# The inverse transform's matrix: a later place for its load on the queue and for its split on ScalarE

## The chip, the cores and the metric

The kernel runs on all 8 cores of one Trainium2 chip, each core on one image of the batch, with no exchange between cores. A time is the device time of the slowest core in microseconds (us). A core has TensorE (PE; its weight loads are listed apart as PEld), VectorE (DVE), ScalarE (ACT), GpSimd (POOL) and SyncE (SP), which here only issues DMAs. A core's data moves on 16 DMA engines.

## The reference, cut to what matters

```
x = x + attention(gn(x))          # layer 0: 12 heads over 1024 tokens, then a projection
v = gn(x)                         # layer 1, per image [768, 32, 32]: 8 blocks of 96 channels
xf = rfft2(v, norm='ortho')       # per channel 32 x 17 complex frequencies
h  = xf * w1 + b1                 # complex 96 x 96 matrix product per block and frequency
h  = h * (sqrt(|h|^2 + 1e-8) > 0.01)
yf = h * w2 + b2                  # second complex matrix product
x  = x + irfft2(yf, norm='ortho')
```

Each transform is a product with a constant matrix that comes as an input: `df` forward, `di` inverse. In the whole kernel a factor of a matrix product is split in two float32r parts, a high one (a copy that rounds) and a low one (the rest), and three products of parts are added.

## The kernel before

The attention, its projection and the projection's epilogue take the time up to about 530 us of the span. What follows is `filter_stage`, layer 1. It works in two turns of four blocks of 96 channels (384 channels a turn). All engines walk one list, `ORDER`, of steps written `what block.item`; each engine executes its own part of a step, strictly in this order. A capital letter is work of this turn, a small one work of the turn before. The steps are:

- G: group statistics (first turn only). N: normalisation of the next turn's channels (DVE) and their folding (POOL). T: the turning of these channels by TensorE.
- F: forward transform of a block (PE), high part by ACT, low part by DVE.
- A: first layer (PE), bias and square by ACT. M: the mask (DVE, two instructions). H: the two parts of the masked values (ACT, then DVE).
- B: second layer of a block in five items (PE), its two parts by ACT and DVE into `f_y`.
- D: one of three parts of the inverse matrix. ACT copies a third of `f_late` to the high half of `f_di` (`split_inverse`, L1293), POOL then makes the low half (L1426).
- I: inverse transform (PE). The first one waits until POOL has made all three low parts (L1202).
- E: ACT, DVE and POOL add the inverse transform to x.

So block numbers count from 0: B2 is the second layer of the third block. Parts of a step that wait keep everything behind them on their engine waiting.

SP issues the DMAs of the stage in a fixed order of its own. `load_w1` brings a block's first-layer weights (96 x 2 runs of 1152 bytes) and its bias, `load_w2` its second-layer weights (97 x 2 runs of 1536 bytes; the 97th row is the bias). The inverse matrix is one load of 128 rows of 9216 bytes into `f_late` (L1114); the ACT part of each D waits for all of it (L1292). All these are issued by SP, so they go by one hardware queue.

Of the kernel before, what the change touches and what calls it, by code (L numbers as in the profile page):

```python
# [69 lines left out]
def after(turn, per_turn, k):  # L70

    return turn * per_turn + (per_turn + k + 1)


def f(ap):
    return ap.bitcast(F32)
# [948 lines left out]
def filter_stage(nc, block, sem, mem, att, ident, same, df, di_in, b1, w_scr, flt, out):  # L1025
# [14 lines left out]
    with ExitStack() as ctx:  # L1040
# [11 lines left out]
        raw = late[:, :].rearrange("p (c n) -> p c n", c=KCH)  # L1052
# [7 lines left out]
        c_loaded, c_hi, c_lo, ones_set = sem("f_c_loaded"), sem("f_c_hi"), sem("f_c_lo"), sem("f_ones_set")  # L1060
# [13 lines left out]


        ORDER = [(w[0], int(w[1]), int(w[3])) for w in """
            G1.0 F0.0 F0.1 G2.0 i2.0 G3.0 F0.2 F0.3 e2.0 i2.1 e2.1 A0.0 G4.0 G5.0 G6.0 F1.0 G7.0 F1.1 N0.0 A0.1 M0.0 D0.0
            F1.2 A0.2 F1.3 N0.1 H0.0 A0.3 M0.1 D0.1 A1.0 F2.0 F2.1 H0.1 A1.1 N0.2 A1.2 F2.2 F2.3 D0.2 B0.0 A1.3 M1.0 B0.1
            B0.2 H1.0 M1.1 F3.0 A2.0 B0.3 B0.4 H1.1 A2.1 F3.1 M2.0 A2.2 A2.3 B1.0 B1.1 M2.1 F3.2 B1.2 H2.0 F3.3 B1.3 A3.0
            B1.4 H2.1 A3.1 T0.0 T0.1 A3.2 B2.0 A3.3 M3.0 B2.1 T0.2 T0.3 B2.2 M3.1 I0.0 H3.0 B2.3 B2.4 H3.1 I0.1 E0.0 B3.0  # L1080
            T0.4 B3.1 T0.5 E0.1 B3.2 T0.6 I1.0 T0.7 E1.0 B3.3 B3.4 I1.1 E1.1
            """.split()]

# [4 lines left out]
        @block.sync  # L1088
        def _(sp):
            def load_w1(k, j):  # L1090
                sp.wait_ge(a_out, after(k - 1, FI, 4 * j + 3))
                blk = k * QB + j
                dst = f(wt[0:BS, j, :]).rearrange("p (a n) -> p a n", a=2)[:, :, 0:W1C]
                sp.dma_start(dst, w_scr[blk, 0:BS, :].rearrange("p (a n) -> p a n", a=2)[:, :, 0:W1C]).then_inc(w1_loaded[j], 16)
                sp.dma_start(bt[:, j, :], b1[blk]).then_inc(w1_loaded[j], 16)

            def load_w2(k, j):
                sp.wait_ge(b_mm, after(k - 1, BI, BN * j + BN - 1))
                dst = f(wt[:, j, :]).rearrange("p (a n) -> p a n", a=2)[:, :, W1C:FW]
                sp.dma_start(dst, w_scr[k * QB + j].rearrange("p (a n) -> p a n", a=2)[:, :, W1C:FW]).then_inc(w2_loaded[j], 16)  # L1100

            def store(k, t):
                for q, added in ((0, add_top), (1, add_low)):
                    sp.wait_ge(added, 2 * (k * QT + t) + 2)
                    rows = slice((k * QT + t) * P, (k * QT + t + 1) * P)
                    sp.dma_start(out[rows, q * HALF:(q + 1) * HALF], x1[:, k * QT + t, q * HALF:(q + 1) * HALF]).then_inc(stored, 16)

            sp.wait_ge(att.ol_done, PROJECT_ITEMS)
            load_w1(0, 0)
            load_w1(0, 1)  # L1110
            load_w2(0, 0)
            sp.wait_ge(flt.p_mm_done, PROJECT_ITEMS)
            sp.wait_ge(flt.d_lo, 2 * QTILES)
            sp.dma_start(raw, di_in).then_inc(c_loaded, 16)  # L1114
            for j in range(2, QB):
                load_w1(0, j)
                load_w2(0, j - 1)
            load_w2(0, QB - 1)
            for k in range(TURNS):
                if k + 1 < TURNS:  # L1120
                    for j in range(QB):
                        load_w1(k + 1, j)
                    for j in range(QB - 1):
                        load_w2(k + 1, j)
                store(k, 0)
                if k + 1 < TURNS:
                    load_w2(k + 1, QB - 1)
                store(k, 1)
                store(k, 2)
            sp.wait_ge(stored, 16 * TURNS * 2 * QT)  # L1130
# [429 lines left out]
```

## Time and profile before

| what | value |
| --- | --- |
| median of 3 runs (lowest to highest) | 671.72 us (670.51 to 673.96) |
| profiled execution: span of its slowest core, core 0 | 664.3 us |
| spans of the other cores | 660.6 to 663.9 us |
| median less profiled span (what lies around the span, and run to run) | 7.4 us |
| PE busy | 619.5 us (93% of the span) |
| DVE, ACT, POOL busy | 446.7, 385.7, 133.7 us |
| DMA of SP's queue | 73.14 MB, 42.4% of 16 engines' span |

The page of the profile cuts the span in 40 slices of 16.6 us and gives each engine's busy share in tenths. PE stands at 9 in nearly all slices; in the three slices from 531 to 581 us, where the filter stage begins, it reads 6, 6, 7, and in the last slice 6. The profiled execution has no time of its own besides its span; the timed runs are longer than the span by the 7.4 us of the table, and a change of the span is taken to be a change of the time.

### The profile page before, as it was taken

The numbers are of one execution on the slowest core, as the hardware profiler recorded it, in microseconds if no ns is written. First come the engines' busy times: TensorE is split into PE (matmuls) and PEld (weight loads), VectorE is DVE, ScalarE is ACT, GpSimd is POOL, SyncE is SP. The second block draws the span as 40 slices with busy tenths as digits, with TensorE's granted clock in tenths as the row PEclk, the third lists the DMA queues.
The fourth block names the chain that finished last, engine by engine and source line by source line (L and its number), as shares of the span: only waits on it lengthen the run. The fifth ranks groups of instructions, "written<-read, shape, count | busy, mean of one in ns | idle before, by whom it ended". The sixth has DMA issues, their size and how long they took to land.

```text
span 664.3 us, 8861 instructions; the slowest of 8 cores (660.6 to 664.3 us)
## 1 busy us (share of the span) xinstructions
PE 619.5 (93%) x3244; PEld 487.6 (73%) x3244; DVE 446.7 (67%) x613; ACT 385.7 (58%) x597; POOL 133.7 (20%) x151
## 2 busy tenths in 40 slices
PE   0899999999999999999999999999989866799996
PEld 0788999777776666666666666677768656799985
DVE  3873332543367787878878878885766856986775
ACT  1352221223378888888898898898720226574861
POOL 4410000000030202202202100000554035614015
PEclk9999999999999999999999999999998897899999
DMA  8346998353369185476468358000350041020122
GB/s 236 128 125 199 257 298 244 130 175 127 118 168 245 18 176 137 68 164 151 83 136 175 98 87 174 18 17 17 89 186 1 4 121 38 24 74 26 56 81 96
DMA packets 73930, 79.13 MB, mean 119 GB/s; under 512 B 34412, under 2 KB 56700, under 8 KB 73760
## 3 DMA queue, kind: packets, MB, share of 16 engines
q1 hardware_dynamic: 72016, 73.14, 42.4%
q0 software_dynamic: 1872, 5.43, 3.1%
q8 instruction: 26, 0.43, 0.3%
q14 instruction: 16, 0.13, 0.1%
HBM read 52.26 MB, written 26.29 MB: 118 GB/s over the span
## 4 chain that ended last, share of the span: by engine, by line
PE 82%; DVE 7%; DMA 4%; ACT 2%; POOL 2%; issue 1%; SPq 1%; POOLq 0%; ACTq 0%
PE a_ps L540 15%; PE a_ps L655 9%; PE a_ps L543 8%; PE a_ps L230 7%; PE a_ps L231 7%; PE a_ps L656 7%; PE a_ps L657 7%; PE a_ps_m L190 6%; PE f_ps_i L1212 4%; PE f_ps_b L1193 3%; DMA f_late<-in_di 3%; PE p_ps L993 3%; PE f_ps_a L1175 2%; PE f_ps_f L1157 2%; POOL p_wl L907 2%; DMA x<-in_same 2%
## 5 line engine op out<-in xcount | busy, mean ns | idle before, releaser
L219 DVE TENSOR_REDUCE a_mx<-a_ps_m 128x1 fp32r<-128x1024 f32 x96 | 117.4, 1223 | 47.0 <-PE a_ps_m L190 47.0
L258 DVE TENSOR_TENSOR a_pl<-x,xt 128x1024 fp32r<-128x1024 f32 x96 | 119.2, 1242 | 13.6 <-ACT xt L249 13.6
L241 ACT ACTIVATE x<-a_ps 128x1024 f32<-128x1024 f32 x96 | 98.0, 1021 | 30.6 <-PE a_ps L231 27.5
L249 ACT ACTIVATE xt<-x 128x1024 fp32r<-128x1024 f32 x96 | 101.8, 1060 | 2.8
L540 PE MATMUL a_ps<-vd,xt 128*128 128x512 f32 x288 | 91.5, 399 | 0.1
L655 PE MATMUL a_ps<-xt,vd 128*128 128x512 f32 x192 | 84.7, 441 | 0.2 <-ACT x L277 0.2
L656 PE MATMUL a_ps<-a_pl,vd 128*128 128x512 f32 x192 | 75.9, 395 | 0.0
L231 PE MATMUL a_ps<-a_q,a_k 128*128 128x512 f32 x192 | 75.9, 395 | 0.0
L230 PE MATMUL a_ps<-a_q,a_k 128*128 128x512 f32 x192 | 75.8, 395 | 0.0
L657 PE MATMUL a_ps<-xt,vd 128*128 128x512 f32 x192 | 75.4, 393 | 0.0
L540 PEld LDWEIGHTS a_ps<-vd,xt 128*128 128x128 f32 x288 | 53.5, 190 | 14.1 <-issue 3.6
L540 PE MATMUL a_ps<-rb,xt 128*128 128x512 f32 x144 | 56.5, 393 | 0.0
L449 ACT ACTIVATE x<-a_ps,q_bias 128x512 fp32r<-128x512 f32 x24 | 16.4, 688 | 67.1 <-PE a_ps L540 67.1
L655 PEld LDWEIGHTS a_ps<-xt,vd 128*128 128x128 f32 x192 | 35.9, 187 | 26.1 <-issue 20.8
L543 PE MATMUL a_ps<-xt,vd 128*128 128x256 f32 x288 | 51.9, 283 | 0.0
L519 DVE SCALAR_TENSOR_TENSOR x<-a_ps,q_bias,x 128x512 fp32r<-128x512 f32 x24 | 17.8, 750 | 50.3 <-ACT x L449 50.3
L190 PE MATMUL a_ps_m<-a_k,a_q 64*128 64x512 f32 x192 | 47.9, 496 | 0.0
L543 PEld LDWEIGHTS a_ps<-xt,vd 128*128 128x128 f32 x288 | 45.0, 192 | 0.1
L190 PEld LDWEIGHTS a_ps_m<-a_k,a_q 64*128 64x128 f32 x192 | 17.8, 183 | 34.5 <-issue 34.4
L657 PEld LDWEIGHTS a_ps<-xt,vd 128*128 128x128 f32 x192 | 36.0, 188 | 8.6
L230 PEld LDWEIGHTS a_ps<-a_q,a_k 128*128 128x128 f32 x192 | 36.1, 188 | 8.1
L231 PEld LDWEIGHTS a_ps<-a_q,a_k 128*128 128x128 f32 x192 | 36.0, 187 | 7.9
(168 smaller groups left out, 1072.2 us busy)
## 6 DMA issues: line engine op xcount, KB each, us to landing
qk_scr<-x SPq DMA_DIRECT2D x24, 512.0 KB, 3.0
a_q<-qk_scr SPq DMA_DIRECT2D x36, 256.0 KB, 7.8
a_k<-qk_scr SPq DMA_DIRECT2D x36, 256.0 KB, 7.5
wp<-in_L_conv_w_qkv SPq DMA_DIRECT2D x9, 768.0 KB, 8.4
v_scr<-x SPq DMA_DIRECT2D x24, 256.0 KB, 5.5
vd<-v_scr SPq DMA_DIRECT2D x12, 512.0 KB, 10.0
w_scr<-xt POOLq DMA_DIRECT2D x8, 509.2 KB, 6.2
o_raw<-in_x SPq DMA_DIRECT2D x6, 512.0 KB, 12.1
```

Source lines behind the costliest of these rows:

```text
L190: mm = pe.matmul(att.ps_m[:, hs], att.q1[rows, r, c * P:(c + 1) * P], k[rows, r, hs], start=True, stop=True)
L219: dve.reduce_max(att.mx[:, r, c:c + 1], att.ps_m[:, :], axis=AX.X).then_inc(att.max_read, 1)
L230: pe.matmul(att.ps_s[:, s % RS, h], att.k1[:, r, c * P:(c + 1) * P], att.q1[:, r, h], start=True, stop=False)
L231: mm = pe.matmul(att.ps_s[:, s % RS, h], att.k2[:, r, c * P:(c + 1) * P], att.q2[:, r, h], start=False, stop=True)
L241: act.activation(att.prob[:, s % RP, :], att.ps_s[:, s % RS, :], ACT.Exp, scale=1 / math.sqrt(D)).then_inc(att.exp_done, 1)
L249: act.activation(att.ph[:, s % RP, :], att.prob[:, s % RP, :], ACT.Copy).then_inc(att.hi_done, 1)
L258: dve.tensor_tensor(att.pl[:, w, :], att.prob[:, w, :], f(att.ph[:, w, :]), ALU.subtract).then_inc(att.lo_done, 1)
L540: mm = pe.matmul(ps[:, r, :], ww[:, w, t, m * P:(m + 1) * P], xx[:, t, a, :], start=first, stop=last)
L543: mm = pe.matmul(ps[:, r, 0:CW], xx[:, t, h, n:n + P], ww[:, w, t, :], start=first, stop=last)
L655: pe.matmul(ps_o[:, h], vo, ph[:, w, h], start=(c == 0), stop=False)
L656: pe.matmul(ps_o[:, h], vo, pl[:, w, h], start=False, stop=False)
L657: pe.matmul(ps_o[:, h], vz, ph[:, w, h], start=False, stop=(c == NT - 1)).then_inc(pv_done, 1)
```

## The change

The load of the inverse matrix is issued after all weight loads of the first turn instead of after the first three, and the three D steps stand around B2.0 of the first turn instead of among the first two blocks' first layers.

```
@@ ORDER @@
-            G1.0 F0.0 F0.1 ... F1.1 N0.0 A0.1 M0.0 D0.0
-            F1.2 A0.2 F1.3 N0.1 H0.0 A0.3 M0.1 D0.1 A1.0 ... F2.2 F2.3 D0.2 B0.0 A1.3 M1.0 B0.1
+            G1.0 F0.0 F0.1 ... F1.1 N0.0 A0.1 M0.0
+            F1.2 A0.2 F1.3 N0.1 H0.0 A0.3 M0.1 A1.0 ... F2.2 F2.3 B0.0 A1.3 M1.0 B0.1
...
-            B1.4 H2.1 A3.1 T0.0 T0.1 A3.2 B2.0 A3.3 ...
+            B1.4 D0.0 H2.1 A3.1 T0.0 D0.1 T0.1 A3.2 B2.0 D0.2 A3.3 ...
@@ sync @@
             sp.wait_ge(flt.d_lo, 2 * QTILES)
-            sp.dma_start(raw, di_in).then_inc(c_loaded, 16)
             for j in range(2, QB):
                 load_w1(0, j)
                 load_w2(0, j - 1)
             load_w2(0, QB - 1)
+            sp.dma_start(raw, di_in).then_inc(c_loaded, 16)
```

On SP the start of the filter stage now reads as follows. `f_late<-in_di` is the inverse matrix, `96x2x288` a first-layer weight load, `97x2x384` a second-layer one, `f_b` the bias.

```order
 L1095 DMA f_b<-in_L_conv_b 96x2
 L1100 DMA f_w<-w_scr 97x2x384 [waits f_b_mm]
-L1114 DMA f_late<-in_di 128x2304 [waits p_d_lo,p_mm_done]
-L1094 DMA f_w<-w_scr 96x2x288 [waits f_a_out]
+L1094 DMA f_w<-w_scr 96x2x288 [waits f_a_out,p_d_lo,p_mm_done]
 L1095 DMA f_b<-in_L_conv_b 96x2
 L1100 DMA f_w<-w_scr 97x2x384 [waits f_b_mm]
...
 L1095 DMA f_b<-in_L_conv_b 96x2
 L1100 DMA f_w<-w_scr 97x2x384 [waits f_b_mm] x2
+L1118 DMA f_late<-in_di 128x2304
 L1094 DMA f_w<-w_scr 96x2x288 [waits f_a_out]
 L1095 DMA f_b<-in_L_conv_b 96x2
```

The inverse matrix's load moves behind three more second-layer weight loads and two more first-layer ones; the waits that stood on it are now on the first-layer load that comes in its place.

On ACT, before, the first D (`f_di<-f_late`) stands behind the first block's second A (`f_hf<-f_ps_a,f_b`, and its square `f_sq`), ahead of F1.2 (`f_xf`), H0.0 (`f_hh`) and all that follows:

```order
L1259 ACTIVATE f_hf<-f_ps_a,f_b 96x272 [waits f_a_mm]
L1263 ACTIVATE f_sq<-f_hf 96x544 [waits f_mag_done,f_a_out]
L1293 ACTIVATE f_di<-f_late 128x768 [waits f_c_loaded]
L1248 ACTIVATE f_xf<-f_ps_f 96x2x144 [waits f_f_mm]
L1259 ACTIVATE f_hf<-f_ps_a,f_b 96x272 [waits f_a_mm,f_h_lo]
L1248 ACTIVATE f_xf<-f_ps_f 96x2x128 [waits f_f_mm]
L1269 ACTIVATE f_hh<-f_hf 96x2x272 [waits f_b_mm,f_mag_done]
```

Changed, these rows follow on each other without the D, and the first D stands behind B1.4 (`f_y<-f_ps_b`), ahead of H2.1 (`f_hh`) and A3.1; T0.0 and T0.1 are the two `xt<-f_ps_f`, and the `f_y` between the second and the third D is B2.0:

```order
L1279 ACTIVATE f_y<-f_ps_b 128x2x96 [waits f_b_mm]
L1293 ACTIVATE f_di<-f_late 128x768 [waits f_c_loaded]
L1269 ACTIVATE f_hh<-f_hf 96x2x272 [waits f_b_mm,f_mag_done]
L1259 ACTIVATE f_hf<-f_ps_a,f_b 96x272 [waits f_a_mm]
L1263 ACTIVATE f_sq<-f_hf 96x544 [waits f_mag_done,f_a_out]
L829 ACTIVATE xt<-f_ps_f 128x384 [waits f_t_mm,f_f_mm]
L1293 ACTIVATE f_di<-f_late 128x768 [waits f_c_loaded]
L829 ACTIVATE xt<-f_ps_f 128x384 [waits f_t_mm]
L1259 ACTIVATE f_hf<-f_ps_a,f_b 96x272 [waits f_a_mm,f_h_lo]
L1279 ACTIVATE f_y<-f_ps_b 128x2x96 [waits f_b_mm]
L1293 ACTIVATE f_di<-f_late 128x768 [waits f_c_loaded]
L1259 ACTIVATE f_hf<-f_ps_a,f_b 96x272 [waits f_a_mm]
```

The three D keep their work and their wait for the whole load; 41 rows of ACT's list that stood behind the first D now stand ahead of it. On PE, DVE and POOL no instruction changes its place.

## Rows read from the trace of the kernel before

**Rows 1.** Cores: span and mean granted clock of the slowest core.

```profile
core 0: 664.3 us, clock 0.983
```

**Rows 2.** Chain that ended last, 530 to 560 us: start, length, what.

```profile
533.29 18.52 DMA f_late<-in_di
```

**Rows 3.** Timeline of ACT: start, length, line, operation [idle before it].

```profile
539.35 0.66 ACT L1263 ACTIVATE f_sq<-f_hf 96x544 f32<-96x544 f32 x1
551.83 0.84 ACT L1293 ACTIVATE f_di<-f_late 128x768 fp32r<-128x768 f32 x1 [11.82 <-DMA f_late<-in_di]
552.58 0.39 ACT L1248 ACTIVATE f_xf<-f_ps_f 96x288 fp32r<-96x288 f32 x1
```

**Rows 4.** Timeline of PE, behind the idle stretch.

```profile
553.49 1.65 PE L1175 MATMUL f_ps_a<-f_xf,f_w 96*96 96x272 f32 x6 [11.67 <-DVE f_xf L1332]
```

**Rows 5.** Windows: length, busy by engine, granted clock, DMA share, GB/s.

```profile
539.00:545.00 6.00, 2.81 (x23) 2.56 (x21) 3.65 (x3) 0.97 (x2) 5.07 (x5) 1.00 0.81 238
545.00:551.00 6.00, 0.00 (x0) 0.00 (x0) 0.00 (x0) 0.00 (x0) 0.85 (x2) 0.65 0.07 27
553.50:557.00 3.50, 3.50 (x15) 3.50 (x16) 3.32 (x5) 3.19 (x7) 2.13 (x2) 0.50 0.07 25
557.00:562.00 5.00, 5.00 (x40) 4.75 (x40) 4.97 (x7) 3.58 (x9) 4.84 (x5) 1.00 0.22 65
559.00:582.00 23.00, 19.28 (x138) 17.96 (x138) 20.94 (x35) 14.76 (x40) 16.25 (x13) 0.93 0.07 25
593.00:640.00 47.00, 46.47 (x372) 44.65 (x371) 34.89 (x81) 31.07 (x81) 10.66 (x6) 1.00 0.16 57
```

**Rows 6.** DMA issues, 529 to 535 us: count, KB each, median us to landing.

```profile
f_late<-in_di SPq DMA_DIRECT2D x1, 1152.0 KB, 18.5
...
f_w<-w_scr SPq DMA_DIRECT2D x1, 291.0 KB
```

**Rows 7.** Timeline of SP: start and length of each issue.

```profile
532.49 0.69 SPq L1100 DMA_DIRECT2D f_w<-w_scr  x1
533.29 5.73 SPq L1114 DMA_DIRECT2D f_late<-in_di  x1
...
542.12 14.28 SPq L1094 DMA_DIRECT2D f_w<-w_scr  x1
...
557.81 12.03 SPq L1100 DMA_DIRECT2D f_w<-w_scr  x2
569.88 12.39 SPq L1094 DMA_DIRECT2D f_w<-w_scr  x1
```

**Rows 8.** Timeline of ACT: B1.4, H2.1 and B2.0.

```profile
581.66 0.33 ACT L1279 ACTIVATE f_y<-f_ps_b 128x192 fp32r<-128x192 f32 x1
581.89 0.65 ACT L1269 ACTIVATE f_hh<-f_hf 96x544 fp32r<-96x544 f32 x1
...
584.62 0.33 ACT L1279 ACTIVATE f_y<-f_ps_b 128x192 fp32r<-128x192 f32 x1
```

**Rows 9.** POOL: low parts of the inverse matrix, ns min/median/max.

```profile
L1426 POOL TENSOR_TENSOR f_di<-f_late,f_di x3: 2012/2306/2317, 568.9 to 573.5; 128x768 fp32r<-128x768 f32 x3
```

**Rows 10.** Timeline of PE: B2.0, first inverse, B3.0.

```profile
583.62 0.81 PE L1193 MATMUL f_ps_b<-f_w,f_hh 97*128 97x192 f32 x6
...
586.98 2.34 PE L1212 MATMUL f_ps_i<-f_di,f_y 128*128 128x256 f32 x15
...
592.66 0.59 PE L1193 MATMUL f_ps_b<-f_w,f_hh 97*128 97x192 f32 x4
```

**Rows 11.** Timeline of DVE: the mask and a low part, with POOL working or not.

```profile
570.36 1.45 DVE L1348 TENSOR_TENSOR f_hh<-f_hf,f_hh 96x544 fp32r<-96x544 f32 x1
...
573.84 2.23 DVE L1342 SCALAR_TENSOR_TENSOR f_hf<-f_sq,f_hf 96x544 f32<-96x544 f32 x1
...
576.99 0.72 DVE L1342 SCALAR_TENSOR_TENSOR f_hf<-f_sq,f_hf 96x544 f32<-96x544 f32 x1
...
579.44 0.72 DVE L1348 TENSOR_TENSOR f_hh<-f_hf,f_hh 96x544 fp32r<-96x544 f32 x1
```

More of the change, by code:

```diff
@@ L1076, in filter_stage @@
         ORDER = [(w[0], int(w[1]), int(w[3])) for w in """
-            G1.0 F0.0 F0.1 G2.0 i2.0 G3.0 F0.2 F0.3 e2.0 i2.1 e2.1 A0.0 G4.0 G5.0 G6.0 F1.0 G7.0 F1.1 N0.0 A0.1 M0.0 D0.0
-            F1.2 A0.2 F1.3 N0.1 H0.0 A0.3 M0.1 D0.1 A1.0 F2.0 F2.1 H0.1 A1.1 N0.2 A1.2 F2.2 F2.3 D0.2 B0.0 A1.3 M1.0 B0.1
+            G1.0 F0.0 F0.1 G2.0 i2.0 G3.0 F0.2 F0.3 e2.0 i2.1 e2.1 A0.0 G4.0 G5.0 G6.0 F1.0 G7.0 F1.1 N0.0 A0.1 M0.0
+            F1.2 A0.2 F1.3 N0.1 H0.0 A0.3 M0.1 A1.0 F2.0 F2.1 H0.1 A1.1 N0.2 A1.2 F2.2 F2.3 B0.0 A1.3 M1.0 B0.1
             B0.2 H1.0 M1.1 F3.0 A2.0 B0.3 B0.4 H1.1 A2.1 F3.1 M2.0 A2.2 A2.3 B1.0 B1.1 M2.1 F3.2 B1.2 H2.0 F3.3 B1.3 A3.0
-            B1.4 H2.1 A3.1 T0.0 T0.1 A3.2 B2.0 A3.3 M3.0 B2.1 T0.2 T0.3 B2.2 M3.1 I0.0 H3.0 B2.3 B2.4 H3.1 I0.1 E0.0 B3.0
+            B1.4 D0.0 H2.1 A3.1 T0.0 D0.1 T0.1 A3.2 B2.0 D0.2 A3.3 M3.0 B2.1 T0.2 T0.3 B2.2 M3.1 I0.0 H3.0 B2.3 B2.4 H3.1 I0.1 E0.0 B3.0
             T0.4 B3.1 T0.5 E0.1 B3.2 T0.6 I1.0 T0.7 E1.0 B3.3 B3.4 I1.1 E1.1
```

## The prediction

> **What bounds the kernel now.** I read the cores first: core 0 is the slowest, with 664.3 us at a mean clock of 0.983, and the rest of the argument is made in its trace [rows 1]. Next the chain that ended last: around the change one link stands out, 18.52 us of DMA, from the issue of the inverse matrix's load at 533.29 to its landing at 551.8 [rows 2]. The timeline of ACT shows what it does: ACT ends a square at 540.0, then stands 11.82 us before the first D, whose wait for the load holds back everything behind it [rows 3]. TensorE idles 11.67 us until 553.49 because it needs what ACT has in its queue [rows 4]. From 593 to 640 it is busy 46.47 of 47 us at full clock [rows 5], so a delay that reaches it there reaches the end.
>
> So removing the wait looks like a gain of up to 11.8 us. Whether it goes is decided by when the load lands in its new place, and for that one has to know why 1152 KB took 18.5 us [rows 6]. The windows say it. From 539 to 545 the DMA share is 0.81 and 238 GB/s; from 545 to 551 it is 0.07 at 27 GB/s, and again 0.07 at 25 GB/s from 553.5 to 557 and over all of 559 to 582 [rows 5]. A share of 0.07 is 1.1 of 16 DMA engines. What one engine carries there must be the second-layer weights: nothing else of size is under way from 559 to 582, and a load of 291 KB (298,000 bytes) [rows 6] at 25 GB/s takes 11.9 us. SP agrees: behind two such loads in a row its issues stand still 12 us at a time (557.81 + 12.03, then 569.88 + 12.39), so it is let go at 569.84 and 582.27, 12.43 us apart, and before that at 556.40, 13.44 earlier [rows 7]. I conclude that each second-layer load runs on one and the same engine, one behind another, and that a load spread over all 16 engines puts its last sixteenth behind whatever waits there. The inverse matrix had one such load ahead of it (issued at 532.49 [rows 7]): 15 engines finish by about 545, the sixteenth drains the weights first, and the landing comes at 551.8.
>
> **The change part by part.**
>
> *The load.* It is now behind four of these weight loads instead of one. The first still starts at 532.49, nothing ahead of it changes. Three more at 12.43 us put the landing at 551.8 + 37.3 = 589.1. From below: three at 11.9 give 587.5. From above: three at 13.44, the longest distance between two releases of SP, give 592.1. I take 589.1, as the period 12.43 stands in the rows of two loads in a row and includes the small shares of other loads. SP's own standstill moves the issue to about 577 (it now stands where the issue let go at 582.27 was, five us earlier because the second weight load no longer waits for the matrix's share); the sixteenth on the busy engine still ends last. The other weights come earlier: the second such load no longer has the matrix ahead of it. What stands behind the matrix on SP are the second turn's weights and the output stores; they are issued a few us later at most, while what uses them shifts by as much, so neither is late by it.
>
> *The ACT steps that move away from the front.* The stall at 540 goes, and with it two more D of 0.84 us [rows 3]. ACT, PE and DVE run up to B1.4 earlier by at most about 15 us: 11.8 and 1.7, and some from the clock. In the trace the granted clock was 0.50 (1.2 GHz) in the 3.5 us after PE resumed [rows 5]; that stretch is spared here. ACT ended B1.4 at 582.0 [rows 8] and now comes to the first D between 566 and 570, the second-layer weights of block 1 landing near 561 (551.8, less the matrix's share of 72 KB at 25 GB/s, 2.9 us, plus 12.4). This saving is worth nothing if the load lands at 589.1: ACT then stands there some 20 us, and behind it wait H2.1, A3.1 and with them B2.0 of PE.
>
> *The ACT steps in their new place.* H2.1, which started at 581.89 [rows 8], now follows the first D: 589.1 + 0.75 = 589.85, 8.0 us later than before. From H2.1 to the end of B2.0's part ACT needed 581.89 to 584.95 [rows 8], 3.06 us, and that is just what stands between the first and the third D, with the second among it: the third starts at 589.85 + 3.06 + 0.75 = 593.7 and ends at 594.5.
>
> *POOL's low parts.* Before, they were long done when the first inverse began at 586.98. Now each starts when its D ends or when POOL is free: 2.31 us each (2.01 at least) [rows 9]. First 589.9 to 592.2; second from about 592.6 (its D follows H2.1, A3.1 and T0.0) to 594.9; third 594.9 to 597.2. The first inverse can start at 597.4 instead of 586.98 [rows 10]: +10.4. With 2.01 each it is 596.6 and +9.8.
>
> *PE's own work ahead of the first inverse.* B2.0 waits for H2.1's low part: 589.85 + 0.65 on ACT, 0.72 on DVE, 0.2 to start, so 591.4. From B2.0 to the first inverse took 583.62 to 586.98, 3.36 us at full clock [rows 10]. PE comes out of some 20 us of idling, so I give it 3.5 us at 0.50, as after the old stall: half of 3.5 is work done, 1.6 are left, ready at 596.5. POOL's 597.2 ends later and hides this.
>
> By the row on DVE beside POOL, low parts of H took 1.45 instead of 0.72 us while POOL worked [rows 11]; that makes PE ready at 597.2, level with POOL, and adds nothing. In the Trainium skill, SBUF — State Buffer, "SBUF: two separate sides", a VectorE instruction with two SBUF inputs and a GpSimd instruction that reads SBUF lock each other out for the whole instruction. By that H2.1's low part would wait out all of the first POOL part, until 592.2, PE would be ready at 598.2 and the time would be 683.1; the rows, with less than a whole POOL part added, speak for the smaller price.
>
> *To the end.* From the first inverse on PE has almost no gaps to absorb a delay [rows 5], so the 10.4 us go through. Sum: 664.3 + 10.4 = 674.7 us of span, and 671.72 + 10.4 = 682.1 us as time: the profiled span and the median of the runs shown stand 7.4 apart, taken as unchanged. With the landing at 587.5 and short POOL parts it is +8.2, 679.9; with the landing at 592.1 it is +13.4, 685.1. That is the forecast's own range.
>
> **The rivals.**
>
> *A. The load is early enough (faster).* If the new place on SP does not hold the last sixteenth, because the second-layer weights do not share one engine or the shares run side by side, the load is in before ACT comes to the first D at 566 or later, and nothing waits. Then the fourth weight load still bounds B3.0: it lands about 589.1 less the matrix's share, 3 us, so 586, against 592.66 where B3.0 started [rows 10]: 6.6 us gained, 665.1. For it speaks only that one load's tail may have other causes; against it, that the 0.07 share goes on for 23 us in which the matrix is no longer under way. It decides from a landing before about 570. 6%. In the Trainium skill, DMA: Bandwidth & Descriptors, "Why a DMA increments its semaphore by 16 and not by 1", a hardware-queue DMA runs on as many engines as the largest number up to 16 that divides its slowest dimension, 97 rows being prime running on one. By this rule A cannot be, since all four loads go to the one engine; the trace's 25 GB/s agrees.
>
> *B. The load is late by its issue alone.* SP issues it near 577 and its share does not wait behind the fourth weight load; then it lands some 6 to 9 us after issue (238 GB/s for most of 1.18 MB, 5 us, and the end), 583 to 585, four to six us earlier than forecast: 676 to 678, at best 675. Against it: the old load's last share ended 7 us behind the other fifteen. 9%.
>
> *C. Later than forecast.* POOL's third part runs beside M3.0 on DVE. The mask's second instruction took 2.23 us beside POOL and 0.72 alone [rows 11]: 1.5 more, and I allow as much again for its first; B2.1 and B2.2's low parts, M3.1 and H3.1 follow on DVE, and B3.0 waits for H3.1. If all of 3.0 stands on that path, the time is 682.1 + 3.0 = 685.1, and more with a late landing. Between it and the forecast stand PE's I0.0 and I0.1. 10%.
>
> **How the numbers follow.** Forecast 75%, A 6%, B 9%, C 10%. About 0.5%, 3.4 us, is what a measurement of this kernel can tell from no change. Faster by over that, below 668.4: all of A, 6%. Within it, up to 675.1: the best end of B and an early landing of the forecast, 5%. Slower: 89%. The range is the forecast's, carried down over most of B to 676 and up over C to 687.
>
> **What would show it.** The timeline of SP should have the load issued near 577 and the tile `f_late` landing near 589, with windows of 0.07 and 25 GB/s from the mid 540s almost to it. ACT should stand about 20 us before the first D, no longer at 540. PE should run through 541 to 553, idle from about 570 to 591, and resume at 0.50. The first inverse should start near 597, released by POOL's third low part, and B3.0 near 603. If the load lands before 580, or ACT does not wait at the first D, the one-engine reading is wrong and so is the sign. If POOL's parts are not what I0.0 waits for, only the size is.

## The result, and the profile after

The changed kernel takes 690.62 us, median of 4 runs (687.89 to 692.78); the kernel before, run beside it, 671.12 (670.18 to 673.96, also 4). The ratio is 1.029, with a 95% interval of 1.0264 to 1.0317: 19.5 us slower, where 10.4 were forecast. Executions in which one die took over 1% longer than the other at a lower clock, or which took over 1.5% more than the fastest of their kernel, are left out of every ratio and median here and in what follows. The profiled execution of the changed kernel took 691.8 us.

The cores: span and mean granted clock, and the medians of the two dies.

```profile
core 0: 678.4 us, clock 0.963
core 1: 676.4 us, clock 0.967
core 2: 690.0 us, clock 0.945
core 3: 683.3 us, clock 0.961
...
core 6: 686.8 us, clock 0.950
...
die 0 (median of its cores): 680.9 us, clock 0.962
die 1 (median of its cores): 679.2 us, clock 0.967
```

Before, the slowest core stood at 664.3 [rows 1] and the fastest at 660.6. Now there are 13.7 us between core 4 (676.3) and core 2, both dies are nearly alike, and two cores, 2 and 6, stand out by a low clock. So there are two things to explain: why a usual core is slower by some 14 us, and why two of them are slower again. Core 0, on which the prediction was worked out, grew by 14.1.

Timeline of ACT on core 2, around the first D: start, length, line, operation [idle before it <- what released it].

```profile
573.68 0.31 ACT L1279 ACTIVATE f_y<-f_ps_b 128x192 fp32r<-128x192 f32 x1
595.07 0.84 ACT L1293 ACTIVATE f_di<-f_late 128x768 fp32r<-128x768 f32 x1 [21.08 <-DMA f_late<-in_di]
595.82 0.64 ACT L1269 ACTIVATE f_hh<-f_hf 96x544 fp32r<-96x544 f32 x1
```

The 11.82 us stall at 540 [rows 3] is gone, and one of 21.08 has come in its place, behind B1.4 and ahead of H2.1. SP's issues on the same core tell why:

```profile
536.74 0.69 SPq L1100 DMA_DIRECT2D f_w<-w_scr  x1
...
545.71 11.56 SPq L1094 DMA_DIRECT2D f_w<-w_scr  x1
...
558.30 12.06 SPq L1100 DMA_DIRECT2D f_w<-w_scr  x2
570.40 12.43 SPq L1118 DMA_DIRECT2D f_late<-in_di  x1
```

The first second-layer load starts at 536.74 (before: 532.49 on core 0 [rows 7]); from there on SP is held for 11.6 to 12.4 us behind each of these loads, and the matrix, the last in the row, lands at 595.0. That is 58.3 us after the first of the four, against 19.3 before, when one was ahead: 39.0 for three, 13.0 each.

The chain that ended last does not name that load at all. It reads, for the 40 us ahead of B2.0 (start, length, what):

```profile
558.30 19.82 DMA f_w<-w_scr
578.12 20.36 issue
```

PE's wait in B2.0 is for H2.1's low part, and H2.1 itself is late only because it stands behind the first D in ACT's queue; the chain has no entry for that and calls it "issue". One has to go to ACT's timeline to see the load.

What POOL does from there, and the first instruction of DVE behind the landing, H2.1's low part:

```profile
595.99 1.80 POOL L1426 TENSOR_TENSOR f_di<-f_late,f_di 128x768 fp32r<-128x768 f32 x1 [31.26 <-ACT f_di L1293]
598.71 1.82 POOL L1426 TENSOR_TENSOR f_di<-f_late,f_di 128x768 fp32r<-128x768 f32 x1 [0.91 <-ACT f_di L1293]
601.22 2.36 POOL L1426 TENSOR_TENSOR f_di<-f_late,f_di 128x768 fp32r<-128x768 f32 x1 [0.69 <-ACT f_di L1293]
```

```profile
596.49 1.88 DVE L1348 TENSOR_TENSOR f_hh<-f_hf,f_hh 96x544 fp32r<-96x544 f32 x1 [22.12 <-ACT f_hh L1269]
```

And PE, from B2.0 (`f_ps_b`) to the first inverse (`f_ps_i`) and B3.0:

```profile
598.48 1.56 PE L1193 MATMUL f_ps_b<-f_w,f_hh 97*128 97x192 f32 x6 [22.91 <-issue]
...
604.93 4.05 PE L1212 MATMUL f_ps_i<-f_di,f_y 128*128 128x256 f32 x15
...
615.13 1.22 PE L1193 MATMUL f_ps_b<-f_w,f_hh 97*128 97x192 f32 x5
```

POOL's third part ends at 603.6 and the first inverse starts 1.3 us later: it is not POOL that it waits for. PE goes from 598.48 to 604.93 without a gap, and takes 6.45 us for what took 3.36 before [rows 10]. The inverse itself takes 4.05 instead of 2.34. The windows show why: length, busy time by engine, granted clock, DMA share, GB/s; the first four of core 2, then two of core 0.

```profile
575.00:598.00 23.00, 0.57 (x5) 0.32 (x3) 1.51 (x1) 2.90 (x6) 1.80 (x1) 0.56 0.34 96
598.50:605.00 6.50, 6.50 (x31) 6.50 (x32) 3.77 (x8) 4.40 (x10) 4.18 (x2) 0.50 0.15 37
605.00:622.00 17.00, 17.00 (x76) 16.02 (x75) 9.20 (x23) 6.46 (x19) 2.85 (x2) 0.50 0.07 22
622.00:680.00 58.00, 57.34 (x449) 54.27 (x447) 41.44 (x100) 34.32 (x91) 13.15 (x8) 1.00 0.14 52
```

```profile
594.30:601.40 7.10, 7.10 (x33) 7.10 (x34) 3.80 (x8) 4.82 (x12) 4.18 (x2) 0.50 0.14 34
601.40:618.00 16.60, 16.60 (x131) 15.41 (x129) 14.13 (x35) 8.42 (x25) 6.21 (x4) 1.00 0.07 25
```

PE idled 22.91 us and the granted clock fell from 1.00 to 0.50 (from 2.4 to 1.2 GHz). On core 0 it came back 7.1 us after PE resumed. On core 2 it stayed at 0.50 for another 17 us in which PE was busy 17.00 of 17.00, 23.6 us in all; the first inverse of core 2 and all that follows until 622 run at half speed, 76 matmuls in 17.00 us against 131 in 16.60 on core 0.

What this costs can be read on every core by one subtraction, from the start of the first inverse to the end of the span:

| core | first inverse starts | span | from there to the end |
| --- | --- | --- | --- |
| before, 0 | 586.98 | 664.3 | 77.3 |
| 0 | 600.74 | 678.4 | 77.7 |
| 1 | 598.91 | 676.4 | 77.5 |
| 3 | 605.57 | 683.3 | 77.7 |
| 4 | 598.27 | 676.3 | 78.0 |
| 5 | 602.18 | 679.8 | 77.6 |
| 7 | 601.30 | 678.6 | 77.3 |
| 2 | 604.93 | 690.0 | 85.1 |
| 6 | 601.83 | 686.8 | 85.0 |

Six cores take what core 0 took before; the two with the late clock take 7.4 us more. The middle column has a second lesson in it: the first inverse starts between 598.3 and 605.6. On seven of the eight cores it starts 9.86 or 9.87 us after the first D (9.66 on core 7), so it moves with the landing, and the landing with the start of the filter stage, which differs by 6 us from core to core (first weight load issued between 527.9 and 534.2). Before, the stage's start spread from 524.9 to 529.5, and the first inverse of seven cores still fell within 2.2 us of each other (584.8 to 587.0; core 6 583.25).

### The profile page after: what moved, and what is told of

Same layout as the page of the kernel before. It is cut to its first block, busy times and chain, and to the rows that moved or that the text cites. A ratio compares the mean times of both kernels' runs of the same rounds, so it can differ in the third digit from the quotient of the medians.

```text
span 690.0 us, 8861 instructions; the slowest of 8 cores (676.3 to 690.0 us)
## 1 busy us (share of the span) xinstructions
PE 634.2 (92%) x3244; PEld 500.9 (73%) x3244; DVE 446.9 (65%) x613; ACT 386.4 (56%) x597; POOL 133.6 (19%) x151
## 4 chain that ended last, share of the span: by engine, by line
PE 82%; DVE 6%; DMA 5%; issue 4%; ACT 1%; POOLq 0%; POOL 0%; SPq 0%; DVEq 0%; ACTq 0%
PE a_ps L540 15%; PE a_ps L655 9%; PE a_ps L543 8%; PE a_ps L230 6%; PE a_ps L231 6%; PE a_ps L656 6%; PE a_ps L657 6%; PE a_ps_m L190 6%; PE f_ps_i L1212 4%; PE f_ps_b L1193 4%; PE p_ps L993 3%; DMA f_w<-w_scr 3%; PE f_ps_f L1157 2%; PE f_ps_a L1175 2%; DMA x<-in_same 1%
## 5 line engine op out<-in xcount | busy, mean ns | idle before, releaser
L540 PE MATMUL a_ps<-vd,xt 128*128 128x512 f32 x288 | 93.3, 406 | 1.2 <-POOL rb L349 1.2
L1193 PE MATMUL f_ps_b<-f_w,f_hh 97*128 97x192 f32 (+1 forms) x240 | 38.1, 309 | 24.2 <-issue 23.4
L1193 PEld LDWEIGHTS f_ps_b<-f_w,f_hh 97*128 97x128 f32 (+1 forms) x240 | 35.0, 223 | 26.0 <-issue 23.8
```

The costliest lines, as they stand in the source:

```text
L540: mm = pe.matmul(ps[:, r, :], ww[:, w, t, m * P:(m + 1) * P], xx[:, t, a, :], start=first, stop=last)
L1193: mm = pe.matmul(ps_b[:, i % 2, 0:2 * BS], hh[0:rows, a, s, B_COL[n]:B_COL[n] + P], w[0:rows, c, W1C + s * 2 * BS:W1C + (s + 1) * 2 * BS], ...
```

## The experiments

### Which half of the change costs: the load or the D

Two kernels put one half back each. The first is the kernel before with the load alone moved, the D still at 540:

```
-            sp.dma_start(raw, di_in).then_inc(c_loaded, 16)
             for j in range(2, QB):
...
             load_w2(0, QB - 1)
+            sp.dma_start(raw, di_in).then_inc(c_loaded, 16)
```

> The kernel before with the other part alone: the load is behind all weight loads of the first turn, the D stay in front. Theory (queue of one engine): the landing does not depend on where the D stand, so it comes near 590 again; ACT stands from 540 to 590, some 50 us instead of 11.8, all but two blocks' work waits behind it: 671 + 38 = 709 us, and up to 10 more where a core's clock comes back late. Rival (the load is late because ACT, at a standstill or not, sets when SP may issue it): landing elsewhere, some us after its issue near 577.

Measured: 709.22 us, ratio 1.056 (1.0459 to 1.0662); 709 was expected. ACT's first D on core 5, the slowest:

```profile
591.48 0.84 ACT L1293 ACTIVATE f_di<-f_late 128x768 fp32r<-128x768 f32 x1 [51.33 <-DMA f_late<-in_di]
```

The load lands 58.7 us after the first second-layer load of this core (issued at 532.77), as in the changed kernel (58.3), although ACT has been waiting for it for 51 us: what makes it late is on the queue and not in what the engines do. The other half is the changed order with the load in its old place:

```
             sp.wait_ge(flt.d_lo, 2 * QTILES)
+            sp.dma_start(raw, di_in).then_inc(c_loaded, 16)
             for j in range(2, QB):
...
             load_w2(0, QB - 1)
-            sp.dma_start(raw, di_in).then_inc(c_loaded, 16)
```

> The changed kernel with one part undone: the load is back at its old place on SP, the three D stay next to B2.0. Theory (one DMA engine carries each second-layer weight load, and a load's last sixteenth queues behind them): the load lands near 552 on core 0, long before ACT comes to the first D near 574, so ACT does not wait there and not at 540 either. The weights are then what comes last: B1.0 waits for the second weight load (near 565), B2.0 for the third (near 578), B3.0 for the fourth (near 591, against 592.7 where it started before). So little is gained: 667 to 672 us. Rival (the D steps in their new place are what costs, by POOL's parts and the mask beside them): as slow as the changed kernel, above 680.

Measured: 671.31, ratio 1.0009 (0.9971 to 1.0046), no change. ACT waits for the load nowhere; so, with the D in their new place, all of the 19.5 us come from the load's place. But the old stall is gone too, and nothing was gained by that. PE's timeline on core 7, the slowest, says who took it, and a window of that core adds to it:

```profile
564.10 2.84 PE L1193 MATMUL f_ps_b<-f_w,f_hh 97*128 97x192 f32 x12 [3.06 <-DMA f_w<-w_scr]
...
576.82 0.91 PE L1193 MATMUL f_ps_b<-f_w,f_hh 97*128 97x192 f32 x6 [1.61 <-DMA f_w<-w_scr]
...
590.36 0.92 PE L1193 MATMUL f_ps_b<-f_w,f_hh 97*128 97x192 f32 x6 [2.62 <-DMA f_w<-w_scr]
```

```profile
595.00:605.00 10.00, 10.00 (x43) 9.10 (x42) 4.94 (x13) 2.63 (x8) 3.57 (x2) 0.50 0.07 26
```

The second-layer weights themselves, one load every 12 to 13 us, are what PE comes up against when the inverse matrix no longer holds it. And the half clock comes with such short idling too: behind these waits core 7 was at 0.50 from 595 to 605, with PE busy throughout. Cores 3 and 4 of this run stood so from their waits near 577 to 600 and took 85.1 us from the first inverse to the end, as cores 2 and 6 of the changed kernel did, though no load of the matrix was late there.

### A size in between: three weight loads ahead of it

```
                 load_w2(0, j - 1)
-            load_w2(0, QB - 1)
             sp.dma_start(raw, di_in).then_inc(c_loaded, 16)
+            load_w2(0, QB - 1)
             for k in range(TURNS):
```

> The changed kernel with the load one place earlier: behind three second-layer weight loads, ahead of the fourth. Theory: each such load ahead of it puts the landing off by 12.4 us: 552 behind one, 590 behind four, so near 577 here (core 0's time scale); ACT comes to the first D near 570 and waits some 7 us. The first inverse starts near 586, as before, and B3.0 waits for the fourth weight load, which lands near 591. 668 to 676 us, about as before. Rival (what costs is the place of the D, or any place behind other loads): half or more of the 19 us loss, 680 us or more.

Measured: 675.47, ratio 1.0089 (1.0058 to 1.0119). The matrix landed between 573.2 and 578.9, so one weight load fewer is 13.5 us earlier against the first of them (44.8 us after it on core 6, 58.3 in the changed kernel on core 2). ACT on core 6, the slowest, and the clock behind it:

```profile
573.92 0.84 ACT L1293 ACTIVATE f_di<-f_late 128x768 fp32r<-128x768 f32 x1 [7.72 <-DMA f_late<-in_di]
```

```profile
577.00:600.00 23.00, 22.68 (x101) 21.81 (x102) 12.48 (x29) 10.54 (x28) 6.19 (x4) 0.50 0.21 60
```

The load is late by 7.7 instead of 21 us, and still the kernel loses 6 by the medians. The profiled execution is the fastest of the six (670.53), and it shows two late cores: the first inverse starts at 583.0 and 583.8 on cores 2 and 6, earlier than before [rows 10], but they need 85.0 and 84.9 us from there, against 77.3 to 77.9 on the other six. Over all six executions of this kernel the median core is at 664.6 us, that of the kernel before, over 28 executions run beside the kernels of these experiments, at 664.3; the median of the slowest core is 673.7 against 667.7. So a usual core loses nothing by this load, and the time rises all the same, since it is that of the slowest of eight.

### Are the weights what the load waits for?

A weight load has 97 rows. In the Trainium skill, DMA: Bandwidth & Descriptors, "Why a DMA increments its semaphore by 16 and not by 1", the number of engines that share a DMA is the largest up to 16 that divides its slowest dimension; 97 is prime, so one. By this rule 96 rows and the last one apart would free the queue. The edit to the changed kernel:

```
-                dst = f(wt[:, j, :])...
-                sp.dma_start(dst, w_scr[k * QB + j]...).then_inc(w2_loaded[j], 16)
+                for rows in (slice(0, BS), slice(BS, BS + 1)):
+                    dst = f(wt[rows, j, :])...
+                    src = w_scr[k * QB + j, rows, :]...
+                    sp.dma_start(dst, src).then_inc(w2_loaded[j], 16)
...
-                    pe.wait_ge(w2_loaded[j], 16 * (k + 1))
+                    pe.wait_ge(w2_loaded[j], 32 * (k + 1))
```

> The changed kernel, each second-layer weight load issued as two: 96 rows and the one bias row. Theory (97 rows go to one engine): 96 rows go to 16 engines and take some 3 us, the DMA share of 0.07 at 25 GB/s is gone, SP is not held, the load of the inverse matrix lands near 550 instead of 590, ACT waits neither at 540 nor at the first D. Then the 11.8 us stall and the slow clock behind it are saved and the weights are never late: 656 to 663 us. Rival (the share of 0.07 is the tail of something else, or SP's issue is what is slow): no such change, 680 us or more.

Measured: median 663.22, ratio 0.9858 with a wide interval (0.9613 to 1.0104), so it was run again in more rounds:

> The changed kernel with the second-layer weights on 16 engines once more, with more rounds, since three good executions gave no narrow interval. Theory: 659 to 664 us, level with the run whose load is at its old place (660.48) within 0.5%.

Measured: 659.75, ratio 0.9837 (0.9814 to 0.9861), the fastest of all. SP's issue of the matrix on core 7, and windows there:

```profile
543.96 0.45 SPq L1120 DMA_DIRECT2D f_late<-in_di  x1
```

```profile
545.00:551.00 6.00, 4.22 (x32) 3.76 (x31) 5.96 (x7) 2.76 (x7) 5.84 (x6) 1.00 0.80 273
559.00:577.00 18.00, 14.73 (x116) 13.54 (x114) 15.60 (x31) 13.30 (x36) 6.88 (x7) 1.00 0.10 25
562.00:567.00 5.00, 4.13 (x34) 3.91 (x34) 4.44 (x9) 3.26 (x9) 2.01 (x2) 1.00 0.00 0
569.00:570.00 1.00, 1.00 (x11) 1.00 (x11) 0.97 (x3) 0.65 (x3) 0.00 (x0) 1.00 0.64 186
```

All eight transfers of second-layer weights are issued within 7.7 us of each other, SP stands nowhere, and the matrix lands 7.7 us after its issue (7.1 in the run before), 21 us ahead of the first D. The rule and the trace agree: the same place in the queue, behind the same weights, is early once these are spread. The window from 559 to 577 has a mean of 25 GB/s, as the one from 559 to 582 had before [rows 5], but is made otherwise: short bursts (0.64 at 569) and 5 us with nothing at all, where before the share stood at 0.07. A low mean alone does not show a transfer on one engine.

Two more kernels say what of the 11 us is the spread's and what the change's. The spread with the load back in its old place:

> The second-layer weights on 16 engines and the D next to B2.0 as in the run with both, but the load of the inverse matrix at its old place on SP. Theory: with the weights spread nothing holds the load at either place, it lands before 545 and ACT comes to the first D near 570, so the place on SP is worth nothing: 659 to 664 us, as with the load behind the weights (663.45). Rival (the load's 1.2 MB holds up the weights behind it): B1.0 later, 665 us or more.

660.48, ratio 0.9849 (0.9815 to 0.9883): with the weights spread, these runs tell no difference between the load's two places. And the spread alone in the kernel before:

> The kernel before with nothing changed but the second-layer weights on 16 engines: load at its old place, D in front. Theory: the load, issued at 533, lands some 7 us later, near 540 to 541, when ACT comes to the first D at 540; the 11.8 us stall shrinks to 1 us or less, and the gain is that of the spread with the D behind: 659 to 664 us. So neither part of the change is needed once the weights are spread. Rival (the D in front cost ACT and POOL time that the blocks need): 666 us or more, and then the D's new place would be worth something.

662.25, ratio 0.9891 (0.9868 to 0.9913). ACT still waits at 540, on core 6:

```profile
544.34 0.84 ACT L1295 ACTIVATE f_di<-f_late 128x768 fp32r<-128x768 f32 x1 [2.99 <-DMA f_late<-in_di]
```

There the first D wait 3 us instead of 11.8 (1.7 to 4.6 on the eight cores; 1 us or less was expected). That leaves 2.5 us by the medians for the D's new place, run beside each other on one chip, with intervals that do not overlap. The change had a use, but only 2.5 us of it, and only behind another edit that is worth 8.3.

### What makes it 19.5 us and not 10.4: the clock, and the spread of the cores

The changed kernel was run again, beside two kernels that keep PE busy:

> The changed kernel once more, beside the others of this call on one chip. It tells apart what belongs to the change and what to the chip or the execution. Theory: ACT waits some 21 us for the load on every core; TensorE's clock is at 0.50 when work resumes, on most cores for 7 to 8 us and on one to three cores for 20 or more; the slowest core is one of these, and cores without it end 12 to 14 us later than before, counted from the first weight load of the stage. Rival (core 2 of the first profile was late because its stage began late): a slowest core without the long stretch at 0.50.

Measured: 681.41, 687.99 and 689.76; ratio 1.0237 (1.0168 to 1.0306). The profiled execution is the one of 681.41, and its slowest core, again core 2, at 679.6 us:

```profile
595.60:602.60 7.00, 7.00 (x33) 7.00 (x34) 3.80 (x8) 4.72 (x12) 4.19 (x2) 0.50 0.14 36
602.60:620.00 17.40, 17.40 (x135) 16.06 (x135) 14.56 (x36) 8.52 (x25) 7.00 (x4) 1.00 0.07 26
```

Here no core has the long stretch: ACT waits as long (20.55 us), the first inverse starts at 602.03, 77.6 us from the end, and the clock is back 7.0 us after PE resumed on the same core that needed 23.6 in the first profile. For this execution it was the rival that came true: core 2 is the slowest because its stage began last (first second-layer load at 534.47, on the others between 528.0 and 532.6). The other two executions have a slowest core at a mean clock of 0.956 and 0.953, against 0.964 or more on all others of their cores; in the first profile cores 2 and 6 stood out in the same way. No trace of these two is kept, but as far as the clocks tell, the same program lands at 681 or at 690 by whether one of eight cores gets its clock back late.

Then PE was given matmuls to do ahead of B2.0 whose result nothing uses, 72 of them at first:

```
                     forward(k, j, n)
+                if what == "B" and (k, j, n) == (0, 2, 0):
+                    for _ in range(72):
+                        pe.matmul(ps_i[:, 1, :], df[:, 0, 0, 0, 0:P], df[:, 0, 0, 0, 0:512], start=True, stop=True)
                 if what == "A":
```

> The changed kernel with 72 matmuls of 128x512 ahead of B2.0 of the first turn, some 16 us at full clock, into a PSUM bank that nobody reads then; their results are not used. TensorE is so kept busy while ACT waits for the load. Theory (what the forecast missed is the clock: after the idle stretch of 23 us it stays at 0.50 for 7 to 8 us on most cores and for 24 us on some, and the slowest core sets the time): the clock is not lowered, B2.0 to B3.0 run at full rate, the cores lie within 4 us of each other, time 680 to 684 us. Rival (POOL's parts beside DVE, or a slower start of the stage, made the rest): the time stays near 690 us.

This one missed. There is no ratio for it; the profiled execution took 685.72, and the matmuls ran out before the landing. PE on core 3, the slowest:

```profile
592.53 1.57 PE L1193 MATMUL f_ps_b<-f_w,f_hh 97*128 97x192 f32 x6 [6.92 <-issue]
```

It still idled 4.4 to 6.9 us, and the clock fell on all cores. Six of them took 77.3 to 78.0 us from the first inverse to the end; cores 3 and 4 took 84.9 and 85.0 (683.9 - 598.99 and 682.0 - 597.03). The 7.4 us are there again, on other cores and behind 7 us of idling instead of 23.

With 98 matmuls PE is busy until about the landing:

> The changed kernel with 98 instead of 72 matmuls ahead of B2.0, some 22 us, so that TensorE is busy until about the time when B2.0 may start; with 72 it still idled for 5.7 to 6.9 us and the clock fell to 0.50 on every core. Theory (the idle stretch takes the clock, the clock the 2 to 10 us over the forecast): the granted clock stays at 1.00 through B2.0 to B3.0, the cores lie within 5 us of each other, and the slowest ends 10 to 12 us later than before: 680 to 683 us. Rival (the clock is lowered at this place whatever the engine did): 0.50 all the same and 685 us or more.

Measured: 679.39, the median of three, ratio 1.0142 (1.010 to 1.0184). A fourth execution took 689.34: core 1 alone stood at 687.6 at a mean clock of 0.973, the others at 670.6 to 679.0. No trace of it is kept, so these matmuls are not shown to prevent every late core. The windows, PE and POOL on core 4, the slowest of the profiled execution:

```profile
572.00:592.00 20.00, 20.00 (x94) 16.71 (x93) 0.00 (x0) 0.00 (x0) 0.00 (x0) 1.00 0.39 110
592.00:612.00 20.00, 19.27 (x143) 17.44 (x142) 17.63 (x35) 14.50 (x37) 9.23 (x5) 1.00 0.09 26
```

```profile
595.49 0.89 PE L1193 MATMUL f_ps_b<-f_w,f_hh 97*128 97x192 f32 x6 [0.21 <-issue]
...
599.61 2.40 PE L1212 MATMUL f_ps_i<-f_di,f_y 128*128 128x256 f32 x15 [0.52 <-issue]
```

```profile
592.96 1.84 POOL L1429 TENSOR_TENSOR f_di<-f_late,f_di 128x768 fp32r<-128x768 f32 x1 [30.76 <-ACT f_di L1296]
595.68 3.82 POOL L1429 TENSOR_TENSOR f_di<-f_late,f_di 128x768 fp32r<-128x768 f32 x2 [0.88 <-ACT f_di L1296]
```

The clock stays at 1.00 here and on six other cores; on core 0, where PE still idled 1.64 us ahead of B2.0, it stood at 0.50 from 593.5 to 596.9. Now PE idles 0.52 us ahead of the first inverse, which starts at 599.61 when POOL's third part ends (599.5): 7.6 us after the first D, on six of the eight cores. All eight then take 77.3 to 77.5 us to the end. This is the changed kernel with the load as late as in it (ACT waits 20.58 us) and, but for core 0, without the half clock. Its median core stands at 674.8 and its slowest at 677.6 in the median of the three, 10.5 and 9.9 above the kernel before (664.3 and 667.7); the changed kernel's, over all seven executions of the two measurements, stand at 678.1 and 687.7. The half clock on all cores is thus some 3 us (3.3 by these medians, 2.3 by the 9.87 and 7.6 us from the first D to the first inverse), and the late return on some, together with the wider spread of the cores, another 6.8 in the time of the slowest. These runs do not part the two.

## Why the prediction was right in sign and short in size

*The load* held. Landing forecast 589.1 on core 0, measured 590.9. Of the 1.8 us, 0.6 is a later start of the stage on that core; the other 1.2 is the price of three more loads, 38.4 us there (39.0 on core 2) instead of the 37.3 of three times 12.43. The estimate's upper end, 13.44 each, covered it. Rival A is excluded, as the load is late behind the weights as they were and early once these are spread, and B too: the landing is 12.2 us behind the end of SP's issue (570.40 + 12.43 on core 2), not 6 to 9.

*ACT in its new place* held: a wait of "some 20 us" was 18 to 23 on the cores of two profiles.

*POOL's low parts* held in size (1.80 to 2.36 us a part; the third ends 8.5 us after the first D on core 2, 8.1 forecast), and fell as the thing that the first inverse waits for.

*PE's own work ahead of the first inverse* is the step that failed. Two terms in it were too small. The first is B2.0's start, forecast 2.3 us behind the landing and measured 3.4: H2.1's low part on DVE took 1.88 us instead of 0.72 and ended 0.6 after POOL's first part, which ran beside it. In the Trainium skill, SBUF — State Buffer, "SBUF: two separate sides", a VectorE instruction with two SBUF inputs and a GpSimd instruction that reads SBUF lock each other out for the whole instruction; I set that aside for the rows of before [rows 11], and here the trace agrees with the page (1.88 to 1.93 us on all cores of the changed kernel and with PE kept busy). The second is the clock: 3.5 us at 0.50, read from core 0 alone [rows 5]. The other cores of the same trace would have said more. Core 1 before, behind its own stall:

```profile
549.40:554.60 5.20, 5.20 (x23) 5.20 (x24) 5.04 (x6) 3.69 (x9) 3.78 (x3) 0.50 0.22 64
554.70:560.00 5.30, 5.30 (x46) 5.30 (x46) 4.78 (x9) 4.90 (x12) 5.22 (x6) 1.00 0.07 24
```

5.2 us there, and 6.0 to 8.0 now on six cores. At half clock throughout, PE's 3.36 us become 6.45, and the first inverse starts 9.87 us after the first D instead of 8.3: PE's work is not hidden by POOL, POOL is hidden by PE. That is the sign which the prediction itself gave for a size that is wrong. With the clock held at 1.00 POOL's third part is what the first inverse waits for, and the median core is 10.5 us above the kernel before, where 10.4 were forecast. That these agree so well is in part luck: the three loads took 38.4 us instead of 37.3, and POOL was done sooner, 7.6 instead of 8.3 us behind the landing.

*To the end* failed on some cores: "the 10.4 us go through" took full clock from the first inverse on, and that nearly holds on six cores of eight in the first profile (77.3 to 78.0 us). On the other two the clock stayed down and the rest took 85.0 instead of 77.3. For core 2 the sum closes: 10.4 forecast, 4.25 from the later start of the stage on this core (536.74 against 532.49), 1.7 from the loads, 1.6 from the landing to the first inverse, 7.75 behind it, 25.7 in all, and 690.0 less 664.3 is 25.7.

Behind both stands how the sum was set up: on one core of one execution, for a time that eight cores decide. What lies around the span of the slowest core is 1.8 us in every execution for which both are known; that the span of before stood 7.4 below the median means that this execution was an even one, by 5.6 us. Over 28 executions of before the slowest core is 3.4 us above the median core (667.7 and 664.3), over 7 of the changed kernel 9.6 (687.7 and 678.1). On the median core the change costs 13.7 us, on the slowest 20.0. So of the 9 us that the forecast fell short, some 3 stand on a usual core and some 6 in the spread, which the sum took as unchanged with its 7.4 us. In the two profiles the spread has two sources: each core's later start of the stage reaches the first inverse undamped, and on some cores the clock is late.

*C*, DVE beside POOL's third part, is not seen: with the clock held and POOL's third part where it was feared, the rest behind the first inverse is 77.3 to 77.5 us, as before.

What decides on which core the clock comes back late stays open. It was seen on cores 2 and 6, on 3 and 4, and on none, behind idling of 23, 9, 7 and 2 us (the last on core 4 with the load in its old place), and with PE busy almost without a gap in it. No run tells the cause.

## What to carry to other kernels

Before moving a load back in a queue, look at what the queue already holds ahead of it: a load over all 16 engines is done when its slowest sixteenth is, and a low DMA share that stands without a break (0.07 here, one of 16 engines) points to a transfer that one engine carries alone. Mend that transfer first; here it was worth 8.3 us without the change and made the place of the load indifferent. And price a new stall of PE with the clock behind it, on all cores and not on one: the time is that of the slowest core, here often the one that gets its clock back last.

## What the runs showed of the hardware that was not expected

- The return to full clock after PE has idled is not one length. In four profiles (the changed kernel twice, with 72 matmuls, and with the load behind three) the clock was back 4.9 to 8.1 us after PE resumed on 26 cores and 23.3 to 23.6 us after it on six, with nothing between, and with PE busy all the time (17.00 of 17.00 us at 0.50). The late return costs 7.4 us each time.
- It does not take a long idle: 4.4 to 6.9 us brought the same late return on two of eight cores, and behind waits of 1.6 to 3.1 us for weights one core ran at 0.50 through 10 us of busy PE. Behind one wait of 1.64 us, with PE busy before it, another core ran at 0.50 for 3.4 us.
- A DVE instruction over two tiles in SBUF that starts beside a POOL instruction ended 0.6 us after it, 1.88 us for what takes 0.72 alone.
